# Rebuilding the setup of an attention kernel: token sums, late statistics and weight splits

**Profiler page.** The page is one execution under the profiler, slowest core; times in us unless marked ns, Lnnn a source line. Parts: engine busy times, 40 slices in busy tenths (PEclk is TensorE's granted clock), DMA queues, the critical chain, the costliest instruction groups (busy, mean ns, idle before and its releaser), DMA issues. The chain is left out here.

```text
span 959.3 us, 23220 instructions
## 1 busy us (share of the span) xinstructions
PE 923.4 (96%) x8023; PEld 808.9 (84%) x8023; DVE 765.4 (80%) x2873; ACT 586.1 (61%) x1836; POOL 411.0 (43%) x782
## 2 busy tenths in 40 slices
PE   4899999999999999999999999999999998999997
PEld 3478898989898989898888989898988886888896
DVE  4856878787878787878879787878787887888876
ACT  3246667675756666757676666666675776544543
POOL 3513444443535354444353534444444444335433
PEclk9999999999999999999999999999999999999999
DMA  9100000000000000000000000000000030000101
GB/s 324 47 1 4 5 1 2 1 2 2 2 1 2 2 2 1 2 2 2 2 2 1 1 2 2 2 2 2 2 2 1 2 100 1 23 24 30 38 23 45
DMA packets 12812, 17.02 MB, mean 18 GB/s; under 512 B 588, under 2 KB 11493, under 8 KB 12696
## 3 DMA queue, kind: packets, MB, share of 16 engines
q1 hardware_dynamic: 11992, 13.35, 4.1%
q10 hardware_dynamic: 704, 2.17, 0.6%
HBM read 11.22 MB, written 4.19 MB: 16 GB/s over the span
## 5 line engine op out<-in xcount | busy, mean ns | idle before, releaser
L1339 POOL TENSOR_SCALAR s<-s,neg_em,inv 128x256 f32<-128x256 f32 x512 | 277.9, 556 | 0.1
L926 ACT ACTIVATE s<-s,neg_m 128x256 f32<-128x256 f32 x512 | 254.4, 501 | 0.0
L1121 DVE CUSTOM_DVE_ANT_0 s<-ps_st,masks 128x256 f32<-128x256 f32 x512 | 186.2, 420 | 0.6 <-issue 0.6
L1336 POOL TENSOR_TENSOR r<-em,inv 128x12 f32<-128x12 f32 x128 | 27.1, 212 | 355.9 <-DVE inv L1153 355.9
L663 PE MATMUL ps_st<-ident,s 128*128 128x128 f32 x1024 | 134.8, 275 | 3.9 <-DVE m L1121 2.6
L924 ACT ACTIVATE em<-neg_m 128x4 f32<-128x4 f32 x128 | 26.6, 208 | 175.6 <-DVE neg_m L1126 175.6
L699 PE MATMUL ps_row<-pt,v 128*64 128x128 f32 (+1 forms) x1536 | 125.3, 312 | 0.7 <-DVE ot_lo L1139 0.7
L663 PEld LDWEIGHTS ps_st<-ident,s 128*128 128x128 f32 x1024 | 113.0, 141 | 14.0 <-issue 7.7
L1133 DVE COPY pt<-ps_st 128x512 f32<-128x512 f32 x128 | 87.5, 684 | 36.8 <-PE ps_st L663 34.9
L699 PEld LDWEIGHTS ps_row<-pt,v 128*64 128x64 f32 x1536 | 91.5, 137 | 27.7 <-issue 1.0
L926 ACT ACTIVATION_READ_ACCUMULATOR s<-s,neg_m 128x1 f32 x512 | 98.5, 192 | 0.0
(11 more groups left out here) (258 smaller groups left out, 2364.2 us busy)
## 6 DMA issues: line engine op xcount, KB each, us to landing
x_res<-in_x SPq DMA_DIRECT2D x8, 512.0 KB, 10.3
out<-f_y SPq DMA_DIRECT2D x14, 256.0 KB, 2.1
raw_k<-in_wk ACTq DMA_DIRECT2D x1, 1024.0 KB, 9.0
raw_v<-in_wv SPq DMA_DIRECT2D x1, 1024.0 KB, 10.3
raw_q<-in_wq ACTq DMA_DIRECT2D x1, 1024.0 KB, 11.9
raw_o<-in_wo SPq DMA_DIRECT2D x1, 1024.0 KB, 10.4
f_int_gate<-in_w_gate SPq DMA_DIRECT2D x1, 768.0 KB, 4.6
f_int_up<-in_w_up SPq DMA_DIRECT2D x1, 768.0 KB, 7.8
```

What stands on the lines that cost most here:

```text
L926: last = nc.scalar.activation(s[:, slot, u, :], s[:, slot, u, :], ACT.Exp, bias=neg_m[:, slot, u:u + 1], accum_out=total[:, slot, u:u + 1])
L1121: nc.vector.tensor_tensor_reduce(out=s[:, slot, u, :], in0=ps_st[k % 2][h][:, tile * WIN:(tile + 1) * WIN], in1=masks[:, at:at + WIN], sca ...
L1339: last = nc.gpsimd.tensor_scalar(s[:, slot, u, :], s[:, slot, u, :], neg_em[:, slot, u:u + 1], inv[:, slot, u:u + 1], ALU.add, ALU.mult)
```

**Timings so far.**

| | before |
|---|---|
| time, median of 3 runs | 957.69 us (957.66 to 957.74) |
| time of the profiled execution | 961.05 us |
| its span | 959.3 us |
| busy share of the span: PE / DVE / ACT / POOL | 96% / 80% / 61% / 43% |
| mean granted PE clock | 0.994 |

**Task.**

```python
# x: (2, 2048, 256); 16 heads of 64; band of 129 tokens; hidden 768
x = x + layernorm(attention(layernorm(x)))
x = x + layernorm(ffn(layernorm(x)))
# attention: Q, K, V = x @ W + b per head; scores outside the band are 0, not -inf,
# so each token's weights run over all 2048 tokens of its batch:
columns = jnp.where(band, scores, 0.0)
attn = softmax(columns, axis=-1)
out = (attn @ V) @ Wo + bo
# ffn: down(silu(gate(x)) * up(x)), int32 weights times 1/127
```

**Change tried.** In the setup block, the row sums on PE cover the first batch only (four groups, after the values but for the first). The statistics of groups 6 and 7 move into the attention block. VectorE sums the second batch's tiles into two partial sums there, in steps 0 to 2, and the bank of columns is filled at the end of step 2 instead of step 0; the sums of V, their places and g follow in steps 3, 4 and 5 instead of 1, 2 and 3. wk is loaded, cast and split in two halves. The splits of wv and wq on POOL are cut in four instructions each; that of wo moves to the attention block, its cast on ACT in step 0 and its low part on POOL. The powers of groups 2 and 3 are one instruction, and so are those of groups 4 to 7. PE and ACT no longer wait for POOL's clears at the head of attention. The statistics of the feed-forward part's first chunk are taken one tile per step over four steps, and those of the second chunk come later in the last stretch. Buffers of setup are put at fixed places inside those of attention.

```diff
 XG = 4
-ROW_GROUPS = 7
+SETUP_GROUPS = 6
+
+Q_SIZE = 2 * 4 * SLOTS * CHUNK
+SLOT3_AT = Q_SIZE + 3 * 4 * 4 * WIN
+PT_AT = Q_SIZE + SLOTS * 4 * 4 * WIN
+OT_SIZE = 4 * PAIRS * CHUNK
+OT_AT = PT_AT + 4 * 2 * 2 * 4 * P
...
 def sum_rows(nc, keep, x_res, g):
 
-    per_batch = TILES // BATCH
     for t in range(g * XG, (g + 1) * XG):
-        nc.tensor.matmul(keep["ps_row"][t // per_batch][0:1, 0:E], keep["rstd"][:, t:t + 1], x_res[:, t, :],
-                         start=(t % per_batch == 0), stop=False)
+        nc.tensor.matmul(keep["ps_row"][0][0:1, 0:E], keep["rstd"][:, t:t + 1], x_res[:, t, :], start=(t == 0), stop=False)
+
+
+def shift_sums(nc, keep, b, scale):
+
+    tiles = slice(b * TILES // BATCH, (b + 1) * TILES // BATCH)
+    shift, shift_chain = keep["shift"], keep["shift_chain"]
+    nc.vector.wait_ge(keep["rstd_done"], 3 + b)
+    nc.vector.wait_ge(keep["mean_done"], 4 + 4 * b)
+    nc.vector.scalar_tensor_tensor(out=shift[:, tiles], in0=keep["mean"][:, tiles], scalar=scale, in1=keep["rstd"][:, tiles],
+                                   op0=ALU.mult, op1=ALU.mult).then_inc(shift_chain, 1)
+    nc.vector.wait_ge(shift_chain, 2 * b + 1)
+    nc.vector.tensor_reduce(out=keep["shift_sum"][:, b:b + 1], in_=shift[:, tiles], axis=AX.X,
+                            op=ALU.add).then_inc(shift_chain, 1)
+
+
+def group_statistics(nc, keep, x_res, g):
+
+    tiles = slice(g * XG, (g + 1) * XG)
+    stats, meanvar, stat_chain = keep["stats"], keep["meanvar"], keep["stat_chain"]
+    nc.vector.wait_ge(keep["x_in"][g], 16)
+    for t in range(g * XG, (g + 1) * XG):
+        nc.vector.bn_stats(stats[:, t, :], x_res[:, t, :]).then_inc(stat_chain, 1)
+    for n, t in enumerate(range(g * XG, (g + 1) * XG)):
+        nc.vector.wait_ge(stat_chain, 2 * XG * g + n + 1)
+        nc.vector.bn_aggr(meanvar[:, t, :], stats[:, t, :]).then_inc(stat_chain, 1)
+    nc.vector.wait_ge(stat_chain, 2 * XG * (g + 1))
+    nc.vector.tensor_scalar(keep["var_eps"][:, tiles], meanvar[:, tiles, 1], EPS, None, ALU.add).then_inc(keep["var_done"], 1)
+    nc.vector.tensor_copy(keep["mean"][:, tiles], meanvar[:, tiles, 0]).then_inc(keep["mean_done"], 1)
...
         def weight_lo(eng, n):
             eng.wait_ge(w_hi[n], 1)
-            eng.tensor_tensor(w[n, "lo"][:, :, :], raw[n][:, :, :], w[n, "hi"][:, :, :].bitcast(F32),
-                              ALU.subtract).then_inc(w_lo[n], 1)
+            for k in range(KE):
+                for half in range(2):
+                    cols = slice(half * VH, (half + 1) * VH)
+                    last = eng.tensor_tensor(w[n, "lo"][:, k, cols], raw[n][:, k, cols], w[n, "hi"][:, k, cols].bitcast(F32),
+                                             ALU.subtract)
+            last.then_inc(w_lo[n], 1)
...
-            load_weight(act, "k")
+            wk_rows = dram["wk"].rearrange("(k p) n -> p k n", p=P)
+            for k in range(KE):
+                act.dma_start(raw["k"][:, k, :], wk_rows[:, k, :]).then_inc(wk_in[k], 16)
             load_weight(act, "q")
             act.wait_ge(bias_t, 1)
             nc.scalar.copy(keep["bias_col"][:, :], ps_bias[:, 0:3 * PAIRS]).then_inc(bias_done, 1)
-            weight_hi("k")
+            for k in range(KE):
+                act.wait_ge(wk_in[k], 16)
+                nc.scalar.copy(w["k", "hi"][:, k, :], raw["k"][:, k, :]).then_inc(w_hi["k"], 1)
...
-            weight_hi("o")
 
         @block.gpsimd
         def _(pool):
             nc.gpsimd.memset(half_neg[:, :], -0.5).then_inc(consts_set, 1)
+            nc.gpsimd.memset(keep["half_wide"][:, :], -0.5).then_inc(consts_set, 1)
+            nc.gpsimd.memset(keep["ones"][:, :], 1.0).then_inc(consts_set, 1)
 
             for part in ("hi", "lo"):
                 nc.gpsimd.memset(xnt[part][:, 1, :, 0:CHUNK].bitcast(F32), 0.0)
-            pool.wait_ge(consts_set, 1)
-
-            for g in range(GROUPS):
+            pool.wait_ge(consts_set, 3)
+
+            for g in range(2):
                 tiles = slice(g * XG, (g + 1) * XG)
                 pool.wait_ge(var_done, g + 1)
                 nc.gpsimd.tensor_tensor(rstd[:, tiles], var_eps[:, tiles], half_neg[:, :], ALU.pow).then_inc(rstd_done, 1)
-                if g in (0, 2):
-                    weight_lo(pool, "v" if g == 0 else "q")
+                weight_lo(pool, "v" if g == 0 else "q")
+            wide = slice(2 * XG, 4 * XG)
+            pool.wait_ge(var_done, 4)
+            nc.gpsimd.tensor_tensor(rstd[:, wide], var_eps[:, wide], keep["half_wide"][:, 0:2 * XG], ALU.pow).then_inc(rstd_done, 1)
...
         @block.vector
         def _(dve):
...
-            for g in range(GROUPS):
-                statistics(g)
+            for g in range(SETUP_GROUPS):
+                group_statistics(nc, keep, x_res, g)
                 if g == 0:
 
                     dve.wait_ge(rstd_done, 1)
-                    dve.wait_ge(shift_chain, 1)
+                    dve.wait_ge(mean_done, 1)
                     for tile in range(3):
                         last = nc.vector.tensor_scalar(xn[:, tile, :], x_res[:, tile, :], mean[:, tile:tile + 1],
                                                        rstd[:, tile:tile + 1], ALU.subtract, ALU.mult)
                     last.then_inc(xn_done, 1)
                 if g == 0:
-                    weight_lo(dve, "k")
+                    for k in range(KE):
+                        dve.wait_ge(w_hi["k"], k + 1)
+                        nc.vector.tensor_tensor(w["k", "lo"][:, k, :], raw["k"][:, k, :], w["k", "hi"][:, k, :].bitcast(F32),
+                                                ALU.subtract).then_inc(w_lo["k"], 1)
                     for k in range(KE):
                         dve.wait_ge(xnt_hi, k + 1)
                         for dst, width in ((xnt["lo"][:, 1, k, CHUNK:XW], HALF), (xnt["lo"][:, 0, k, :], XW)):
                             hi = xnt["hi"][:, 1, k, CHUNK:XW] if width == HALF else xnt["hi"][:, 0, k, :]
                             last = nc.vector.tensor_tensor(dst, ps_x[k][:, 0:width], hi.bitcast(F32), ALU.subtract)
                         last.then_inc(xnt_lo, 1)
-                if g < 2:
+                if g == 1:
 
                     dve.wait_ge(bias_done, 1)
-                    keys_lo(g * PAIRS // 2, PAIRS // 2)
-            for b in range(BATCH):
-                shift_sums(b)
-            weight_lo(dve, "o")
+                    keys_lo(0, PAIRS)
+            shift_sums(nc, keep, 0, -1.0)
 
         @block.tensor
         def _(pe):
...
-            for g in range(ROW_GROUPS):
-                if g == 1:
-                    pe.wait_ge(w_lo["k"], 1)
-                    pe.wait_ge(xnt_lo, KE)
-                    project_keys()
-                if g == 2:
-                    pe.wait_ge(w_lo["v"], 1)
-                    project_values()
-                pe.wait_ge(rstd_done, g + 1)
+            sum_rows(nc, keep, x_res, 0)
+            pe.wait_ge(w_lo["k"], KE)
+            pe.wait_ge(xnt_lo, KE)
+            project_keys()
+            pe.wait_ge(w_lo["v"], 1)
+            project_values()
+            pe.wait_ge(rstd_done, 3)
+            for g in range(1, 4):
                 sum_rows(nc, keep, x_res, g)
...
             def misc_emptied(*user):
 
                 old = MISC[MISC.index(user) - 1]
-                if user == ("x", 1, 0):
-                    pe.wait_ge(row_out, BATCH)
-                elif user == ("x", 2, 0):
+                if user[0:2] == ("x", 2):
+                    pe.wait_ge(diag_set, user[2] + 1)
+                if user == ("r", 0):
                     pe.wait_ge(g_done, 1)
-                elif old[0] == "x":
+                if old[0] == "x":
                     pe.wait_ge(xnt_lo, xnt_count(old[1], old[2]))
                 elif old[0] == "r":
                     pe.wait_ge(rt_done, old[1] + 1)
...
-            def finish_rows():
-
-                sum_rows(nc, keep, x_res, TILES // XG - 1)
-                for b in range(BATCH):
-                    nc.tensor.matmul(keep["ps_row"][b][0:1, 0:E], keep["shift_sum"][:, b:b + 1], ones,
-                                     start=False, stop=True).then_inc(row_mm, 1)
-
-            def turn_rows():
-
-                pe.wait_ge(row_out, BATCH)
+            def finish_row():
+
+                pe.wait_ge(keep["shift_chain"], 2)
+                nc.tensor.matmul(ps_o[0:1, 0:E], keep["shift_sum"][:, 0:1], ones[:, :], start=False,
+                                 stop=True).then_inc(row_mm, 1)
+
+            def sum_columns():
+
+                pe.wait_ge(sum_done, TILES // 2)
                 pe.wait_ge(xnt_lo, xnt_count(1, 1))
                 for k in range(KE):
-                    for b in range(BATCH):
-                        at = k * BATCH + b
-                        last = nc.tensor.matmul(ps_misc[:, at:at + 1], xsum_row[0:1, b, k * P:(k + 1) * P],
-                                                ones[0:1, 0:1], start=True, stop=True)
```

(128 more changed lines are left out.)

36 lines of the change are left out of this document (14 added, 22 removed).

**After the run.** Run time went up by 1.0%.

| | before | after |
|---|---|---|
| time, median of 4 runs each | 957.72 us (957.66 to 961.34) | 968.27 us (967.72 to 969.01) |
| ratio after / before | | 1.010 (1.0087 to 1.0113) |
| time of the profiled execution | 961.05 us | 968.14 us |
| its span | 959.3 us | 966.3 us |
| busy: PE / DVE / ACT / POOL, us | 923.4 / 765.4 / 586.1 / 411.0 | 918.8 / 773.9 / 586.6 / 417.8 |

The change made the kernel 10.5 us slower. TensorE is busy for 4.6 us less after the change, and the kernel is still slower: the time is lost in waiting, not in work.

What follows compares the result with a forecast made beforehand. The prediction took TensorE to set the pace once attention runs (busy 96% of the span), so the first attention step's start and VectorE's debt count: 13 - 4.5 + 0.5 = 9 us faster, 948.7 us, range 944.0 to 954.0.

Steps and rivals of the forecast that it cites:

- What the setup gains: Ahead of the first attention step: 7.4 + 4.0 + 2.5 + 1.5 - 2.5 = about 13 us earlier.
- The second batch's row sums: Setup, TensorE: 32 row-sum passes removed, 7.0 us, and the closing product, 0.4; 7.4 us gained.
- TensorE's wait of 3.98 us at the end of setup: Gate ahead of attention: wo_lo and POOL's clears no longer hold it; 4.0 us gained.
- the clock stayed at 1.00 across it: Stretch 45 to 50 us: granted clock 1.00 instead of 0.50 with the gap gone; some 2.5 us gained.
- the keys began: Setup: halves of wk let wk_lo start during ScalarE's cast; keys about 1.5 us earlier.
- The new wait for POOL's power: Setup, after the values: TensorE idles 2.5 us, as POOL issues the wide power behind wq_lo.
- What VectorE then owes: Attention steps 0 to 2: added VectorE work makes masks and low parts late, TensorE waits; 4.5 us charged.
- the sixteen sums: VectorE, steps 0 to 2: 16 accumulations of 256 columns at 0.4 to 0.5 us each, 6.5 to 7 us.
- the two groups' statistics: VectorE, steps 0 to 2: 1.40 us of bn_stats plus some 0.5 for each of two groups, 3.8 us.
- The other side that the prediction named: Steps 1 to 3: POOL blocks VectorE, masks late, TensorE stalls over 15 us; ends at 960; chance of slower 0.05.
- VectorE's idle time in the first steps: VectorE, busy 7.24 of 10 us at 60 to 70 us: 10.5 us more over about 30 us fills its idle time.
- The feed-forward statistics: Feed-forward part: spreading its statistics is worth half a microsecond, within error.

Runs made afterwards that it cites:

- one-column sums: The changed kernel with each of VectorE's 16 sums 1 column wide instead of 256, no other edit: 966.93 us, ratio to before 1.0073.

**Why the prediction was wrong.**

The prediction was 948.7 us, 9 us faster, with a range of 944 to 954 and 0.92 on faster. Measured: 968.27 us, 10.5 us slower.

**What the setup gains: right in kind, too high.** It expected TensorE to reach the first attention step 13 us earlier, and the trace shows 10.3 (42.64 against 52.98 us). Even that is probably flattered by the traced execution of the kernel before: its mean clock was 0.994, where 34 of the 36 executions beside the experiments had 0.995 to 0.998, and its only half clock outside setup is the last microsecond. By that an ordinary setup of the kernel before is 1 to 4 us shorter (an estimate: 0.001 to 0.004 of 959 us), which fits the 3.5 us by which the medians differ more than the traces. The second batch's row sums left TensorE, TensorE's wait of 3.98 us at the end of setup became 0.30, the clock stayed at 1.00 across it, and the keys began at 14.5 us instead of 16.2. The new wait for POOL's power (one instruction for two groups of tiles) is 3.30 us, where 2.5 were charged. The prediction left out a wait of 1.84 us among the keys: VectorE takes the second group's statistics ahead of the keys' low parts, and two small instructions in them, 0.17 us each in the kernel before, took 1.36 and 1.31 us beside POOL's subtraction for wv. From 20.8 to 24 us a pair of TensorE's products then took 0.63 us instead of 0.40; that cost nothing against the kernel before, whose keys had 0.63 us from 16.8 to 19.4.

**What VectorE then owes: the step that failed.** The prediction charged 4.5 us for sums and statistics moved onto VectorE in the first three steps. The charge is 19.9 us: a lead of 10.3 us at step 0 is a lag of 9.6 at step 6. The work itself was underpriced: the sixteen sums took 9.80 us where 6.5 to 7 were expected, the two groups' statistics 3.9 as expected. The mechanism was named (masks and low parts come late, also through POOL's work on wo, and TensorE waits), its size was off by a factor of four. The other side that the prediction named, VectorE blocked by POOL's subtractions and TensorE stalled for over 15 us, described what happened; its time of 960 us was still too mild, as it kept the setup's gain of 13 us. Three things are in those 19.9 us:

1. **Waits of TensorE, 14.1 us more than before**: 15.5 us (9.10 + 3.27 + 1.43 + 1.00 + 0.36 + 0.37) against 1.4. The prediction set 10.5 us of work against VectorE's idle time in the first steps (2.76 of 10 us, so 8.3 in 30). Even work that fits in total is free only if it fits the holes. Here it stood ahead of what TensorE needed next.
2. **The clock, about 5.3 us**, worked out from the trace: behind the 9.1 us wait TensorE worked 3.7 us at half clock (granted clock 0.50 up to 65.0 us), behind the 3.3 us wait 6.8 us (0.50 from 78.7 to 85.5); half of each stretch is lost. The Trainium skill's "TensorE: Matmul & The Clock Gate", in "HAM oscillation — how this bites in real kernels", describes this: a kernel whose TensorE falls idle between stretches of work starts the next stretch at the low clock. The trace agrees for these two, 0.50 behind both gaps, while behind the waits of 1.00 and 1.43 us it stayed at 1.00. It does not always come with the start of the work: in setup the clock fell at 20.7 us, when TensorE had been at work again for 1.2 us behind a wait of 1.84.
3. The remaining 0.5 us isn't placed.

**The main cause.** The second batch's token sums went from TensorE into VectorE's in-order queue, ahead of the masks and the copy of v that free TensorE's banks, while POOL was made to subtract at the same time. TensorE stood 9.1 us for the copy of v and 3.3 us for the last sum, and then worked at half clock. Three edits to the changed kernel show it: with POOL's subtraction for wo shrunk to one column per row block it took 964.8 us, with the sums' columns turned behind the scores instead of ahead of them 964.8, with the four earliest sums moved behind the copy of v 966.7, and with all three 960.4, level with the kernel before. With the sums one column wide as well, nearly all of them left out, it took 957.0. So 11.2 us of the changed kernel's time, more than all of its loss, hang on where these sums stand, on POOL's subtraction beside them and on their amount.

**Contention was in the "other side" but not in the sum.** The sums were priced at 0.4 to 0.5 us each. The trace of the kernel before held the warning: a four-column instruction of VectorE (var_eps), 0.17 us elsewhere, lasted 4.05 us beside POOL's 4.66 us subtraction for wq:

```profile
27.31 4.66 POOL L281 TENSOR_TENSOR wq_lo<-raw_q,wq_hi 128x2048 fp32r<-128x2048 f32 x1
```

```profile
27.94 4.05 DVE L357 TENSOR_SCALAR var_eps<-meanvar 128x4 f32<-128x4 f32 x1
```

The first four sums took 4.26 us together beside POOL's subtraction, 1.68 with it shrunk, and one-column sums still 2.26. In the Trainium skill, "SBUF — State Buffer", section "SBUF: two separate sides", VectorE and GpSimd share one pair of ports, which an instruction holds until it ends; a VectorE instruction in a two-port mode, or one with two SBUF inputs beside a GpSimd instruction that reads SBUF, is blocked meanwhile. The trace agrees in kind: the four bn_stats with one input took 1.40 us beside POOL and alone, and masks, which read PSUM and SBUF, took 0.42 beside the subtraction for wo in the kernel with the four sums late, while small instructions rose from 0.17 to as much as 1.36 us, about one of POOL's four instructions (5.02 / 4 = 1.26 us).

**The feed-forward statistics: sign right, size probably low.** They were put at half a microsecond. With them as before, the changed kernel took 970.96 us, 2.7 us more (1.2 by the ratios to the kernel before). In the traces the lag from step 6 to the first hidden product falls by 2.5 us in the changed kernel and grows by 0.2 with them as before.

**What stays open.** With all three edits and narrow sums the kernel is 2.3 us under the before kernel beside it, not 9. In its trace the stretch from step 0 to step 6 still takes 8.2 us longer than before (73.6 against 65.5), 5.1 of it TensorE's waits and an estimated 1.7 the clock. Of what is left, the traces show 1.8 us of wait for the copy of v, 1.6 for masks and, in its setup, 2.28 for the keys' low parts and 3.40 for the power; the two groups of statistics moved into the first steps were not taken away alone, and no experiment takes the 8.2 us apart. What the sums would cost put back on TensorE in the changed kernel wasn't tried.

**What to carry to other kernels.**

Work moved onto an engine with 20% idle time isn't free: look up which instruction stands behind the insertion point in that engine's queue and who waits for it. Putting the insertion behind it helps, but is not enough where the amount fills the queue: here it gained 1.6 to 2.9 us and made the next masks late. Price a VectorE instruction by what POOL does at that moment; next to a POOL subtraction a small VectorE instruction lasted nearly as long as POOL's (4.05 of 4.66 us). A wait of TensorE can cost more than its length: behind those of 9.1 and 3.3 us the work ran at half clock for 3.7 and 6.8 us.

**What the runs showed of the hardware.**

- POOL's power took 1.01 us for 4 columns, 1.65 for 8 and 2.91 for 16. Merging four of them into one of 16 columns saves some 1.1 us of POOL's time but makes its first user wait for all of it: VectorE stood 1.78 us.
- The clock in setup differs from run to run of nearly the same setup code: the same 24 row-sum passes took 5.34 us after the change, 7.03 with the four sums late or the columns late, and 8.26 with narrow sums, as the granted clock was 0.50 in none of them, for 3.4 us of them and for nearly 6. Step 0 began at 42.6 us in the first, 44.3 and 44.4 in the next two and 43.2 in the last, which bounds what a single trace can tell.
